# A gated scan's input products: features read in place and the bank written permuted

### What does this kernel compute?

```python
def step(h, i):
    x = jnp.take(h_e, i, axis=1)
    row = jnp.take(norm_adjT, i, axis=1)
    x_par = jnp.einsum('bj,bjd->bd', row, h)
    iou = x @ W_ioux.T + b_ioux + x_par @ W_iouh.T + b_iouh
    r, z = jnp.split(iou, 2, axis=1)
    r, z = (jax.nn.sigmoid(r), jax.nn.sigmoid(z))
    hc = jnp.tanh(x @ W_coux.T + b_coux + x_par * r @ W_couh.T + b_couh)
    h_new = z * x_par + (1.0 - z) * hc
    h = jax.lax.dynamic_update_slice(h, h_new[:, None, :], (0, i, 0))
    return (h, None)
```

### Which lines change?

The tile `featq`, ScalarE's copies into it and their semaphore go. The 12 products of a group read the features where the DMA has put them, graph by node (contiguous for the first group of a block, in runs of 8 floats for the others), and write the bank through a permuted view, so that the bank holds node by graph as before. The loads of the first group and of the other seven get a semaphore each, on which TensorE now waits itself.

```diff
-        featq = sb("featq", [P, DC, SUB, NB])
...
-                    if piece == 0:
-                        pe.wait_ge(featq_done, (it * 2 + hf) * NS + s + 1)
+                    if piece == 0 and s < 2:
+                        pe.wait_ge(feats_ld[s], 16 * (it * 2 + hf) + 16)
                     bank, at = gate_at(m, k2)
                     w, col = (wx_iou, m * P) if m < 4 else (wx_co, (m - 4) * P)
-                    ins = whole(bank[:, at:at + SUB * NB], w[:, k, col:col + P],
-                                featq[:, k].rearrange("p q b -> p (q b)"), m < 3 and k == 0, False)
+                    src = feats0[:, k] if s == 0 else feats[:, k, :, (s - 1) * SUB:s * SUB]
+                    ins = whole(bank[:, at:at + SUB * NB].rearrange("p (q b) -> p b q", b=NB), w[:, k, col:col + P],
+                                src, m < 3 and k == 0, False)
...
-            def by_node(k):
-
-                s = k % NS
-                act.wait_ge(own_done, k + 1)
-                if s == 0:
-                    act.wait_ge(feats_ld, 32 * (k // NS) + 32)
-                src = feats0 if s == 0 else feats[:, :, :, (s - 1) * SUB:s * SUB]
-                nc.scalar.activation(featq[:], src.rearrange("p c b q -> p c q b"), ACT.Copy).then_inc(featq_done, 1)
-
...
-            by_node(0)
...
-                    by_node((it * 2 + hf) * NS + 1)
...
-                        if s < NS - 2:
-                            by_node((it * 2 + hf) * NS + s + 2)
-                        else:
+                        if s >= NS - 2:
                             keep()
...
-                        if g == NE - 4 and not (final and hf):
-                            by_node((it * 2 + hf + 1) * NS)
```

More of the change, by code:

```diff
@@ L746, in gated_scan @@
         st_ld = [sem(f"st_ld{g}") for g in range(NO)]
-        feats_ld, kept = sem("feats_ld"), sem("kept")
-        featq_done, own_done = sem("featq_done"), sem("own_done")
+        feats_ld, kept = [sem(f"feats_ld{k}") for k in range(2)], sem("kept")
+        own_done = sem("own_done")
         cols_ld = [sem(f"cols_ld{k}") for k in range(2)]
@@ L782, in columns @@
                 if g == 2:
-                    sp.dma_start(feats0, x3T0[blk]).then_inc(feats_ld, 16)
+                    sp.dma_start(feats0, x3T0[blk]).then_inc(feats_ld[0], 16)
                 sp.dma_start(cols[g % 2], adj_cols[blk, g]).then_inc(cols_ld[g % 2], 16)
@@ L799, in _ @@
             sp.dma_start(pairs_dv, pairs[0][0:NU, :]).then_inc(pairs_st, 16)
-            sp.dma_start(feats[:], x3T[0]).then_inc(feats_ld, 16)
+            sp.dma_start(feats[:], x3T[0]).then_inc(feats_ld[1], 16)
             for g in range(4, NO):
@@ L820, in _ @@
                     sp.wait_ge(own_done, blk * NS + 1)
-                    sp.dma_start(feats[:], x3T[blk]).then_inc(feats_ld, 16)
+                    sp.dma_start(feats[:], x3T[blk]).then_inc(feats_ld[1], 16)
                 sub_loads(blk * NS)
```

### What did one profiled run look like?

How to read it: one execution, slowest core, us unless ns; L and a number is a source line. 1 busy time by engine, 2 the same in 40 slices (tenths; PEclk the granted TensorE clock), 3 DMA queues, 4 the chain that set the end, 5 groups by cost and what they waited for, 6 DMA issues and landing times.

```text
span 4337.1 us, 109886 instructions
## 1 busy us (share of the span) xinstructions
PE 4014.0 (93%) x44513; PEld 2958.8 (68%) x44513; DVE 2274.5 (52%) x8654; ACT 1555.9 (36%) x4540; POOL 1500.4 (35%) x3076
## 2 busy tenths in 40 slices
PE   7999999999999999999489898998989989899896
PEld 4666666666666666666377777777777777777775
DVE  3455555555554554545235555555555555555555
ACT  1222222122222222222034544545445454454545
POOL 1212212211221221221035454454554545445455
PEclk9999999999999999999799999999999999999998
DMA  3211211112212211220521202212121120211201
GB/s 108 55 43 49 59 39 55 53 48 64 59 49 63 59 53 59 59 63 21 153 69 28 91 27 64 61 38 81 27 67 52 40 80 27 73 46 44 75 27 27
DMA packets 262859, 244.25 MB, mean 56 GB/s; under 512 B 170384, under 2 KB 218192, under 8 KB 257232
## 3 DMA queue, kind: packets, MB, share of 16 engines
q1 hardware_dynamic: 246672, 209.96, 16.1%
q0 software_dynamic: 5120, 16.78, 1.7%
q10 hardware_dynamic: 10560, 10.49, 0.8%
HBM read 192.85 MB, written 44.34 MB: 55 GB/s over the span
## 4 chain that ended last, share of the span: by engine, by line
PE 41%; DVE 5%; ACT 3%; issue 2%; ACTq 1%; DVEq 0%; DMA 0%; POOL 0%; POOLq 0%; SPq 0%
PE A L839 12%; PE B L839 8%; PE X L845 6%; PE Z L839 5%; PE B L845 3%; PE Z L845 3%; PE A L845 3%; ACT T L1042 1%; ACTq L998 1%; ACT newrows L1065 1%; DVE T L1245 1%; DVE T L1231 1%; PE T L965 1%; PE Z L978 0%; DVE newrows L1290 0%
## 5 line engine op out<-in xcount | busy, mean ns | idle before, releaser
L282 PE MATMUL O<-w,hT 128*128 128x256 f32 x2048 | 459.5, 380 | 0.0
L282 PEld LDWEIGHTS O<-w,hT 128*128 128x128 f32 x2048 | 385.5, 191 | 63.7 <-issue 15.3
L364 ACT ACTIVATE agg<-G 128x512 f32<-128x512 f32 x192 | 114.7, 597 | 778.6 <-PE G L205 778.6
L839 PE MATMUL A<-xz,wh_iou 128*64 128x64 f32 x4096 | 291.9, 234 | 100.5 <-DVE xz L1250 74.4
L435 POOL TENSOR_SCALAR rr<-ss 128x1 f32<-128x1 f32 x128 | 27.6, 216 | 1020.8 <-ACT sqj L371 1020.8
L839 PEld LDWEIGHTS A<-xz,wh_iou 128*64 128x64 f32 x4096 | 205.6, 137 | 240.0 <-DVE xz L1250 191.2
L1042 ACT ACTIVATE A<-A,bias 128x32 f32<-128x32 f32 x512 | 134.0, 262 | 633.1 <-PE A L839 633.1
L839 PE MATMUL Z<-xz,wh_iou 128*64 128x64 f32 x8192 | 327.2, 222 | 0.0
L839 PE MATMUL A<-xz,wh_co 128*64 128x64 f32 x4096 | 308.1, 235 | 11.0 <-DVE xz L1228 6.8
L845 PE MATMUL X<-sel,newrows 128*128 128x128 f32 x1792 | 270.6, 290 | 45.4 <-ACT newrows L1065 45.4
L533 DVE TENSOR_TENSOR xa<-O,xa 128x256 f32<-128x256 f32 x128 | 54.0, 422 | 459.3 <-PE O L282 459.3
(11 more groups left out here) (151 smaller groups left out, 9008.8 us busy)
## 6 DMA issues: line engine op xcount, KB each, us to landing
adjT<-in_adj_T SPq DMA_DIRECT2D x32, 1024.0 KB, 4.8
adj_in<-in_adj SPq DMA_DIRECT2D x32, 1024.0 KB, 6.6
pairs<-pairs_dv SPq DMA_DIRECT2D x64, 448.0 KB
x_in<-in_x SPq DMA_DIRECT2D x32, 512.0 KB, 6.9
newrows<-in_adj_cols SPq DMA_DIRECT2D x32, 512.0 KB, 3.5
sel<-in_adj_cols SPq DMA_DIRECT2D x32, 512.0 KB, 3.6
out<-newrows POOLq DMA_DIRECT2D x64, 256.0 KB, 3.9
x3T<-x3Tb SPq DMA_DIRECT2D x64, 224.0 KB, 3.1
```

Source lines behind the costliest of these rows:

```text
L282: last = nc.tensor.matmul(O[t % 2][:, 0:D], hT[t % 2][:, k, :], w2[:, k, :], start=(k == 0), stop=(k == HC - 1))
L364: nc.scalar.activation(dst[:, c, :], G[c][:], ACT.Copy).then_inc(g_evac[layer], 1)
L839: last = nc.tensor.matmul(o[j:j + STRIP], lhsT[:, j:j + STRIP], rhs, start=start, stop=stop, skip_group_check=True)
```

### How long did it take before?

| | |
|---|---|
| median of 3 runs | 4341.64 us |
| the profiled execution | 4338.95 us |
| its span | 4337.1 us |
| granted TensorE clock, mean | 0.985 of full speed |
| TensorE busy | 4014.0 us (93%) |
| VectorE busy | 2274.5 us (52%) |
| ScalarE busy | 1555.9 us (36%) |
| GpSimd busy | 1500.4 us (35%) |

### What was expected?

The prediction took TensorE and a chain of ScalarE and VectorE steps to bound the scan in turn. With passes of unchanged length, 4341.6 - 4.6 (block starts) - 2 (block ends) = 4335 us, range 4318 to 4420 us.

### Did it help?

About level: a run takes 0.3% less time than it did.

The changed kernel takes 4327.83 us (median of 8 runs, 4323.35 to 4331.75) against 4341.55 us for the kernel before (median of 8 runs): a ratio of 0.997 with a 95% interval of 0.9959 to 0.9981, a gain of 13.7 us, which that interval puts between 8 and 18 us. The profiled execution took 4331.75 us, the slowest of its eight, with a span of 4330.0 us and the same mean granted clock, 0.985.

The account below looks back on a forecast made before the run.

Parts of the forecast that it names:

- The likeliest outcome: Whole kernel: time within 0.2% of before, chance 0.40; against 0.25 for faster and 0.35 for slower by over 0.2%.
- Passes of unchanged length: TensorE's input products: a pass, about 0.28 us for 256 columns, is slow enough to hide slower access; no time added.
- The strongest way to a slower kernel: TensorE's passes: accumulating at 128 bytes costs 0.14 us more on 1,536 passes, 215 us, a third hidden; about 4480 us.
- Nothing is won at the end of a group: At a group's end the copy is over before the row copy, which waits 0.20 us for TensorE's transposes; no gain.
- The start of a block: The second group's copy stands ahead of the first sigmoid; removing it wins 0.57 us, 8 times: 4.6 us.
- A microsecond or two at the blocks' ends: Removing the copy at a block's end may give a microsecond or two in all; VectorE sets the pace there.

### Why was the prediction right in direction and too small?

The main cause of the gain is that ScalarE's feature copies no longer stand ahead of work that the next products wait for, at two kinds of places: ahead of the first sigmoid of a block, and ahead of the row copy at the end of a block's first group. In the first block TensorE's own wait for the first copy, 1.8 us, went too. With all 64 copies put back, unread, the kernel took 4342.0 us, a ratio of 1.0002 (0.9993 to 1.0011) to the kernel before at 4342.35 us; with 47 of them put back at the other places it took 4330.2 us, near the changed kernel's 4327.8 us.

- **The time.** Forecast were 4335 us, a gain of 6.6 us; measured were 4327.8 us, a gain of 13.7 us (8 to 18). The likeliest outcome was taken to be a change within 0.2%; it was 0.3%. That the direction came out right is in part luck: of the 10.9 us that the traces show, 3.9 us come from a place that the prediction had ruled out and most of 4.0 us from one that it had not told apart.
- **Passes of unchanged length: right in the outcome.** The prediction expected the permuted write, 128 bytes from one column to the next, to hide behind a float32 pass of about 1.1 ns a column. It had divided the length of four merged passes by four; passes start 0.216 us apart in both traces (the median), which is 0.84 ns a column. No run tells whether there is a slower access that hides behind the pass, or none. In both traces the 24 passes ahead of each block but the first take 5.37 us, and four passes in a gap are followed by the next gate after 1.06 us, whether the features are read contiguously or in runs of eight. The strongest way to a slower kernel, half a pass more on 1,536 passes and about 4480 us (beyond the forecast's own range, which ended at 4420 us), did not happen. The Trainium skill's page "PSUM — Partial Sum Buffer" (Specifications (TRN2)) says that any non-contiguous access pattern slows matmuls significantly; this case does not agree for float32 products that accumulate into 32 by 8 permuted columns: 5.37 us for the 24 passes with either pattern.
- **"Nothing is won at the end of a group": wrong for the first group of each block.** The prediction read one later group's end, where the copy starts right behind the last activations and is over before the transposes are. In a block's first group only the 12 input products fill the gaps, and they last until the eighth node; the copy waits 0.70 us for them and so ends after the transposes do. The row copy was late, and the products behind it by 0.48 us, in 8 blocks: 3.9 us. This term, put at nothing, is the step that failed. With these 8 copies alone put back, TensorE's wait for the row copy went from 41.6 back to 45.4 us.
- **The start of a block: right place, mis-sized term.** Forecast were 0.57 us in each of 8 blocks, 4.6 us. In seven blocks the way to the first row became 0.33 to 0.47 us shorter, 3.0 us. The first sigmoid does come 0.57 us earlier, but the later two, which ran right behind it before, now wait for their own gate products and come only 0.32 us earlier; VectorE needs both for the row. The first block was taken to be like the others and was not: there the products also waited 1.8 us for the first copy, and a table load of 1.28 us stood behind the second one, ahead of the first sigmoid. That block gained 4.0 us in the two profiles: 3.1 us up to its first row and 0.9 us up to its second. The 0.9 us are a consequence of the first. TensorE sat idle for 2.05 us waiting for the late sigmoids, and right after, from 2206.8 to 2210.2 us, its granted clock was 0.5 (1.2 GHz); the same drop stands at this place in both kernels that have the copies at the starts put back, and in none of the three without them. With 9 copies alone put back, TensorE's wait for the first nodes went from 0.4 back to 6.8 us.
- **A microsecond or two at the blocks' ends: not found, and not refuted.** With the copies there, and those of the second to sixth groups, put back, the kernel took 2.4 us more than the changed one, within the scatter of both; no interval inside a block grew by more than 0.05 us, and TensorE's waits for rows and first nodes stayed at 41.6 and 0.4 us. The stretches between the blocks differ by up to 4 us from one trace to the next with these copies or without, which hides a smaller effect of the copies in them, if there is one.
- **What adds up.** 3.9, 3.0 and 4.0 us are 10.9 us, inside the interval of the measured gain. The remaining 2.8 us have the size of a difference in the granted clock: its mean was 0.9861 over the 8 runs of the changed kernel and 0.9849 over 28 of the kernel before, and within the runs of one kernel 0.001 more goes with about 2.8 us less (an estimate from 72 runs of six kernels). Whether the change raised the clock, as it did in the first block, or chance did, is not shown.

### What carries over to other kernels?

Work that is removed from an engine with spare time is worth only what stood ahead of something on the path: here 17 of 64 equal copies carried the gain that the traces show, and the other 47 nothing that could be measured. So read every kind of boundary before a removal is costed (the first group of a block, the first block, the last), not one ordinary case; a copy that is hidden in one group sits in the way in another where its own wait ends later. In the view of waits, the wait for the instruction that follows the removed one on its engine bounds from above what the removal gives at that place directly, and the bound can be loose: of 45.4 us that TensorE waited for the row copy 3.8 went, of 6.8 us for the first nodes 6.4.

### What did the runs show of the hardware that was not expected?

- A float32 pass of 256 columns that accumulates into PSUM with neighbouring columns 128 bytes apart was as fast as a contiguous one (passes 0.216 us apart and 24 of them in 5.37 us either way); other types and distances were not tried.
- ScalarE's copy with a reordered read is slow for its size: 1,175 ns for 512 elements a partition from SBUF, against 597 ns for a plain copy of 512 elements from PSUM. That the source is SBUF does not explain it: in the same traces squares of 1,024 elements, read in order from SBUF, take 1,058 ns.
- ScalarE's table load does not wait for the data of the activation that it serves. Without copies behind the last evacuation it ran at 2200.26 us, 6.2 us ahead of the first sigmoid and hidden; with the copies at the starts put back it ran behind the second copy, at 2203.77 us, with the first sigmoid right behind it at 2205.07 us. It took 1.28 us each time; the Trainium skill's page "ScalarE: Activation LUTs" (What ACT_TABLE_LOAD costs) has about 1283 ns, and the traces agree.
